# Stage A transposes as identity products in 64x64 quadrants, a bank for each sequence

## The edit

The transposes of prob, q and k become products with the identity (`turned`): for each pair of heads four 64x64 products, one for each sequence and head, 32 for a tile. Sequence b goes to bank b, all eight pairs side by side, so ScalarE copies a bank for each sequence, and `pT` takes four copies of 64x512 instead of eight of 64x256. All of a set is waited for ahead of it and signalled once. The waits of prob's set (with both banks) stand ahead of the last matmul of `qkv` block 1, those of q's ahead of the gate's last matmul, and those of k's behind `attend`. k's set moves from behind `qkv` block 5 to right behind `attend`, and ScalarE copies kT ahead of the second copy of v.

```diff
@@ -454,7 +454,7 @@
                     if live(t):
                         dve.wait_ge(qkv_full, NW * t + b + 1)
                         if b == 0:
-                            need(dve, kt_full, 2 * (t - 2) + 2)
+                            need(dve, kt_full, t - 1)
                         nc.vector.tensor_copy(raw[:, r, b * BANK:(b + 1) * BANK], qkv_bank[b % 3][:]).then_inc(raw_done, 1)
 
                 def reduce(b):
@@ -476,7 +476,7 @@
                         need(dve, sub_done, 2 * (t - 1) + half + 1)
                         nc.vector.tensor_reduce(top, scores, AX.X, ALU.max).then_inc(max_done, 1)
                         dve.wait_ge(max_done, 2 * t + half + 1)
-                        need(dve, pt_full, 2 * (t - 2) + half + 1)
+                        need(dve, pt_full, t - 1)
                         nc.vector.tensor_tensor(
                             prob[:, r, half * BANK:(half + 1) * BANK].rearrange("p (c j m) -> p j c m", j=2, m=SEQ),
                             scores, top.unsqueeze(3).broadcast_to((P, 2, HB // 2, SEQ)),
@@ -654,18 +654,15 @@
                         act.wait_ge(sub_done, 2 * t + half + 1)
                         nc.scalar.activation(part, part, ACT.Exp, scale=float(HD) ** -0.5).then_inc(exp_done, 1)
 
-                def place_probs(half):
+                def place_probs(b):
 
                     t = i - 4
                     if live(t):
-                        src = tr_bank[half][:].rearrange("p (c n) -> p c n", n=P)
-                        act.wait_ge(pt_full, 2 * t + half + 1)
+                        src = tr_bank[b][:].rearrange("p (c n) -> p c n", n=SEQ)
+                        act.wait_ge(pt_full, t + 1)
                         need(act, pv_full, t)
                         for j in range(2):
-                            for b in range(2):
-                                last = nc.scalar.copy(
-                                    pT[b * SEQ:(b + 1) * SEQ, half * 4:half * 4 + 4, j, :],
-                                    src[j * HD:(j + 1) * HD, :, b * SEQ:(b + 1) * SEQ])
+                            last = nc.scalar.copy(pT[b * SEQ:(b + 1) * SEQ, :, j, :], src[j * HD:(j + 1) * HD, :, :])
                         last.then_inc(pT_done, 1)
 
                 def high_o(b):
@@ -711,22 +708,22 @@
                                          accum_out=g_sum[:]).then_inc(gexp_done, 1)
                 t, r = i - 2, (u - 2) % 2
                 if live(t):
-                    for half in range(2):
-                        act.wait_ge(qt_full, 2 * t + half + 1)
-                        need(act, s_full, t - 1)
-                        nc.scalar.activation(qT[:, r, half * 4:half * 4 + 4, :],
-                                             tr_bank[half][:].rearrange("p (c n) -> p c n", n=P), ACT.Identity,
+                    act.wait_ge(qt_full, t + 1)
+                    need(act, s_full, t - 1)
+                    for b in range(2):
+                        nc.scalar.activation(qT[:, r, :, b * SEQ:(b + 1) * SEQ],
+                                             tr_bank[b][:].rearrange("p (c n) -> p c n", n=SEQ), ACT.Identity,
                                              bias=qb, scale=qg).then_inc(qT_done, 1)
                 keep_v(0)
                 high_o(0)
                 high_o(1)
+                if live(t):
+                    act.wait_ge(kt_full, t + 1)
+                    for b in range(2):
+                        nc.scalar.activation(kT[:, r, :, b * SEQ:(b + 1) * SEQ],
+                                             tr_bank[b][:].rearrange("p (c n) -> p c n", n=SEQ), ACT.Identity,
+                                             bias=kb, scale=kg).then_inc(kT_done, 1)
                 keep_v(1)
-                if live(t):
-                    for half in range(2):
-                        act.wait_ge(kt_full, 2 * t + half + 1)
-                        nc.scalar.activation(kT[:, r, half * 4:half * 4 + 4, :],
-                                             tr_bank[half][:].rearrange("p (c n) -> p c n", n=P), ACT.Identity,
-                                             bias=kb, scale=kg).then_inc(kT_done, 1)
 
             over_tiles(act, step)
 
@@ -814,13 +811,44 @@
                                                     pT[seq, c, j, :], start=True, stop=True)
                 last.then_inc(pv_full, 1)
 
-            def four_transposes(i, k, src, full, ready=None):
-                tr_wait(pe, i, k)
-                for c in range(4):
-                    if c == 3 and ready is not None:
-                        ready(i)
-                    last = nc.tensor.transpose(tr_bank[k % 2][:, c * P:(c + 1) * P], src[:, c * P:(c + 1) * P], ident)
+            def turned(src, full):
+
+                for c in range(PAIRS):
+                    for b in range(2):
+                        seq = slice(b * SEQ, (b + 1) * SEQ)
+                        for j in range(2):
+                            part = slice(j * HD, (j + 1) * HD)
+                            last = nc.tensor.matmul(tr_bank[b][part, c * SEQ:(c + 1) * SEQ],
+                                                    src[seq, c * P + j * HD:c * P + (j + 1) * HD],
+                                                    ident[seq, seq], start=True, stop=True)
                 last.then_inc(full, 1)
+
+            def pt_ready(i):
+
+                t = i - 4
+                if live(t):
+                    pe.wait_ge(prob_done, 2 * t + 2)
+                    tr_wait(pe, i, 2)
+                    tr_wait(pe, i, 3)
+                scores_ready(i)
+
+            def qt_ready(i):
+
+                t = i - 2
+                if live(t):
+                    pe.wait_ge(qkn_done, NQK * t + 2)
+                    if isinstance(i, int):
+                        tr_wait(pe, i, 4)
+                    tr_wait(pe, i, 5)
+
+            def kt_ready(i):
+
+                t = i - 2
+                if live(t):
+                    pe.wait_ge(qkn_done, NQK * t + 4)
+                    if isinstance(i, int):
+                        tr_wait(pe, i, 6)
+                    tr_wait(pe, i, 7)
 
             def project(i, u):
 
@@ -858,15 +886,9 @@
                         last = nc.tensor.transpose(tr_bank[1][:, k * P:(k + 1) * P],
                                                    tok[:, (u - 6) % 4, k * P:(k + 1) * P], ident)
                     last.then_inc(gt_full, 1)
-                qkv(i, u, 1)
-                t, r = i - 4, (u - 4) % 2
-                if live(t):
-                    for half in range(2):
-                        pe.wait_ge(prob_done, 2 * t + half + 1)
-                        four_transposes(i, 2 + half, prob[:, r, half * BANK:(half + 1) * BANK], pt_full,
-                                        scores_ready if half else None)
-                else:
-                    scores_ready(i)
+                qkv(i, u, 1, pt_ready)
+                if live(i - 4):
+                    turned(prob[:, (u - 4) % 2, :], pt_full)
                 scores(i, u)
                 qkv(i, u, 2)
                 qkv(i, u, 3)
@@ -876,22 +898,24 @@
                     if isinstance(t, int) and t == 0:
                         pe.wait_ge(wg_in, 32)
                     for k in range(KD):
+                        if k == KD - 1:
+                            qt_ready(i)
                         last = nc.tensor.matmul(logit, tokT[:, k, :], wg_sb[:, k, :], start=k == 0, stop=k == KD - 1)
                     last.then_inc(gate_full, 1)
+                else:
+                    qt_ready(i)
                 t, r = i - 2, (u - 2) % 2
                 if live(t):
-                    for half in range(2):
-                        pe.wait_ge(qkn_done, NQK * t + half + 1)
-                        four_transposes(i, 4 + half, raw[:, r, half * BANK:(half + 1) * BANK], qt_full)
+                    turned(raw[:, r, 0:2 * BANK], qt_full)
                 qkv(i, u, 4, attend_ready)
                 if tail:
                     project(i, u)
                 attend(i, u)
+                if live(t):
+                    kt_ready(i)
+                    pe.nop(nofuse=True)
+                    turned(raw[:, r, 2 * BANK:4 * BANK], kt_full)
                 qkv(i, u, 5)
-                if live(t):
-                    for half in range(2):
-                        pe.wait_ge(qkn_done, NQK * t + 2 + half + 1)
-                        four_transposes(i, 6 + half, raw[:, r, (2 + half) * BANK:(3 + half) * BANK], kt_full)
                 if not tail:
                     project(i, u)
```

## The program it belongs to

```python
# x (128, 64, 256): 128 sequences of 64 rows; H, HD = 16, 64; E, DD = 8, 1024; all float32
shift = silu(t) @ W_ada.T + b_ada
h = _ln(x, ln1_g, ln1_b) + shift
qkv = (h @ Wqkv.T).reshape(b, n, 3, H, HD)
q = _ln(qkv[:, :, 0].transpose(0, 2, 1, 3), qn_g, qn_b)
k = _ln(qkv[:, :, 1].transpose(0, 2, 1, 3), kn_g, kn_b)
v = qkv[:, :, 2].transpose(0, 2, 1, 3)
attn = softmax(einsum('bhnd,bhmd->bhnm', q, k) / sqrt(HD))
o = einsum('bhnm,bhmd->bhnd', attn, v).transpose(0, 2, 1, 3).reshape(b, n, H * HD)
x = x + o @ Wout.T
# then a mixture of experts over all 8192 rows of x: softmax gate, top 1024 rows for each
# of 8 experts, layer norm, fc1, gelu, fc2, weighted scatter-add
...
```

## Where the time went without the edit

| | us |
|---|---|
| measured, median of 3 | 1697.81 (1697.37 to 1700.48) |
| the profiled execution's own time | 1700.06 |
| its span in the profile | 1698.1 |
| TensorE busy | 1584.7 (93%) |
| VectorE busy | 1348.9 (79%) |
| ScalarE busy | 1063.8 (63%) |
| GpSimd busy | 963.3 (57%) |

### Its profile

How to read it: one execution, slowest core, us unless ns; L and a number is a source line. 1 busy time by engine, 2 the same in 40 slices (tenths; PEclk the granted TensorE clock), 3 DMA queues, 4 the chain that set the end, 5 groups by cost and what they waited for, 6 DMA issues and landing times. The chain is left out here.

```text
span 1698.1 us, 49338 instructions
## 1 busy us (share of the span) xinstructions
PE 1584.7 (93%) x17136; PEld 1373.3 (81%) x17136; DVE 1348.9 (79%) x2854; ACT 1063.8 (63%) x2219; POOL 963.3 (57%) x1601
## 2 busy tenths in 40 slices
PE   4999999999999999999999999975549999999998
PEld 3788888888888888888888888865438888888897
DVE  7988988888988989898898888863967567676753
ACT  3777777777777767777777777762006553466453
POOL 5856565655556565655556565542136666766673
PEclk9999999999999999999999999996559999999999
DMA  4001010101101010101101010001202343433332
GB/s 145 20 14 37 27 39 28 39 27 31 35 27 40 27 40 26 40 27 33 33 27 40 27 39 24 21 30 52 79 26 82 70 86 65 95 84 67 55 76 25
DMA packets 56728, 76.75 MB, mean 45 GB/s; under 512 B 8160, under 2 KB 50400, under 8 KB 54496
## 3 DMA queue, kind: packets, MB, share of 16 engines
q1 hardware_dynamic: 44256, 56.92, 10.3%
q0 software_dynamic: 12288, 17.05, 6.3%
HBM read 48.51 MB, written 25.43 MB: 44 GB/s over the span
## 5 line engine op out<-in xcount | busy, mean ns | idle before, releaser
L337 POOL TENSOR_TENSOR prob<-prob,p_inv 128x512 f32<-128x512 f32 x128 | 135.2, 1057 | 395.4 <-DVE p_inv L495 395.4
L769 PE MATMUL bank<-w_hi,h_hi 128*128 128x512 f32 x768 | 330.9, 431 | 6.9 <-POOL w_lo L297 3.2
L769 PE MATMUL bank<-w_lo,h_hi 128*128 128x512 f32 x768 | 306.0, 398 | 0.0
L769 PE MATMUL bank<-w_hi,h_lo 128*128 128x512 f32 x768 | 305.3, 398 | 0.0
L349 POOL TENSOR_TENSOR raw<-raw,rstd 128x512 f32<-128x512 f32 x256 | 262.3, 1056 | 5.0
L666 ACT COPY pT<-bank 64x256 f32<-64x256 f32 x512 | 187.6, 367 | 48.4 <-PE bank L822 42.2
L647 ACT ACTIVATE sq<-raw 128x512 f32<-128x512 f32 x256 | 160.8, 628 | 42.9 <-DVE ss L466 26.1
L458 DVE COPY raw<-bank 128x512 f32<-128x512 f32 x256 | 175.1, 686 | 11.9 <-PE bank L769 9.6
L769 PEld LDWEIGHTS bank<-w_hi,h_hi 128*128 128x128 f32 x768 | 146.0, 190 | 39.3 <-POOL w_lo L297 3.6
L769 PEld LDWEIGHTS bank<-w_hi,h_lo 128*128 128x128 f32 x768 | 145.7, 190 | 34.8
L466 DVE TENSOR_REDUCE ss<-sq 128x8 f32<-128x512 f32 x256 | 166.5, 671 | 0.3 <-ACT sq L647 0.3
(11 more groups left out here) (150 smaller groups left out, 4329.1 us busy)
## 6 DMA issues: line engine op xcount, KB each, us to landing
tokx<-row SPq DMA_DIRECT2D x64, 132.0 KB, 1.8
xs<-in_x SPq DMA_DIRECT2D x64, 128.0 KB, 2.1
xr<-in_x SPq DMA_DIRECT2D x64, 128.0 KB, 2.2
out_x<-tok SPq DMA_DIRECT2D x64, 128.0 KB, 2.0
f_raw<-in_fc1T SPq DMA_DIRECT2D x8, 1024.0 KB
f_raw<-in_fc2T SPq DMA_DIRECT2D x8, 1024.0 KB, 4.9
raw<-in_wqkvT SPq DMA_DIRECT2D x4, 512.0 KB, 5.3
v_sb<-in_wqkvT SPq DMA_DIRECT2D x2, 512.0 KB, 7.3
```

What stands on the lines that cost most here:

```text
L337: nc.gpsimd.tensor_tensor(part, part, p_inv[:, half, :].unsqueeze(2).broadcast_to((P, HB, SEQ)), ALU.mult).then_inc(prob_done, 1)
L769: last = nc.tensor.matmul(qkv_bank[b % 3][:], hh[:, r, k, :], ww[:, k, cut], start=n == 0, stop=n == 3 * KD - 1)
```

## Timing with the edit

The kernel now needs 7.2% more time.

The kernel after takes 1820.19 us (median of 4 runs, 1815.13 to 1826.85) against 1698.55 us before. The ratio is 1.0717, with a 95% interval of 1.068 to 1.0754: slower by 122 us, over twice the forecast of 56 and outside its range.

What follows compares the result with a forecast made beforehand. It took TensorE's stream to bound stage A and summed 0.24 + 0.25 + 0.35 + 0.1 = 0.94 us a step, about 56 us over some 60 full steps, to 1754 us, with a range of 1712 to 1782.

Steps and rivals of the forecast that it cites:

- TensorE sets the pace: Stage A: TensorE busy 399.16 us of 400, so lengthening its stream lengthens every step; smaller copies into pT gain nothing.
- A set of 32 quadrant products costs 0.08 us more than eight transposes: Sets of prob, q and k: 1.02 us each against about 0.94, 0.24 us a step for three.
- A border around q's set, 0.25 us: q's set becomes an island; going from full-array work to quadrants and back costs 0.25 us a step.
- k's set waits 0.3 to 0.4 us for the copies into qT: Behind attend, k's set needs both banks, so both copies of qT: a stall of 0.3 to 0.4 us.
- Prob's set waits 0.1 us for hf: Prob's wait stands ahead of a matmul starting about 618.0, and hf ends at 617.91: another 0.1 us.
- The sum, 0.94 us a step, 56 us in all: Stage A: 0.24 + 0.25 + 0.35 + 0.1 us a step, over some 60 full steps, all on the path.
- these four terms: Per step: three quadrant sets 0.24, q's border 0.25, k's stall 0.35, prob's wait for hf 0.1 us.
- joining the two sets as a gain: Prob's set joins scores, which adds no border between full-array and quadrant work; such a border was priced at 0.25 us.
- The strongest case for the other side: Identity quadrant products issue at 0.7 us a set, waits absorbed: 0.3 us a step saved, 1680 us; faster: chance 0.10.

Runs made afterwards that it cites:

- the two with padding that was left out: The kernel after with 64, then 128 no-operations at the head of TensorE's program, which the compiler left out: 1816.19 and 1810.18 us.

## Review

### Why the prediction was wrong

**The main cause of the measured outcome.** The kernel became 122 us slower (1698.55 to 1820.19 us), in two parts of nearly equal size. The longer stream of TensorE and the waits moved in it cost 1.04 us in a step of 17.29 us, about 60 us. Most of the rest, 0.88 us a step and about 50 us, is TensorE running out of instructions in the burst of prob's set and scores, where a boundary between two blocks of 256 instructions falls late in it. With 24 more products in one step of four of the loop, which moved the boundaries by 98 instructions, the long stalls in the loop were gone and the kernel took 1790.23 us, less in spite of more work. With prob's set put back to transposes they were gone there too and it took 1771.55 us.

**TensorE sets the pace: right.** Before the change it was busy 399 us of 400 in stage A. ScalarE's smaller number of copies (1034.5 us busy instead of 1063.8) gained nothing.

**A set of 32 quadrant products costs 0.08 us more than eight transposes: right in its rate.** All new sets load 64 rows in 1.02 us, as scores and attend did.

**A border around q's set, 0.25 us: right.** The gate and q's set took 1.76 us instead of 1.39, 0.37 more, where the sum had 0.25 + 0.08. The rows that the 0.25 was read from give a little less for the way back from attend: 1.43 us from its start to the second matmul behind it, less 1.02 for the set and 0.23 for a regular matmul, is 0.18. The way in comes on top.

**k's set waits 0.3 to 0.4 us for the copies into qT: nearly right.** From attend's start to that of the next work it took 1.37 us instead of 1.09, 0.28 more. With k's set put back behind block 5 the two undisturbed steps ahead of the loop took 18.11 us instead of 18.33. The kernel took 1799.96 us, 20 us less, but there one of the three stalls also came in only 3 passes of 13.

**Prob's set waits 0.1 us for hf: too small.** Block 1, whose last matmul stands behind this wait, took 1.73 to 2.01 us in the four steps of the loop, 1.85 on average, and 1.60 us in the two steps ahead of the loop: 0.25 us. It is this wait: in all 52 steps of the loop the last weight load of block 1 came 0.11 us after VectorE had signalled the second half of hf.

**The sum, 0.94 us a step, 56 us in all: right for a step without a stall (1.04), and wrong as the whole.** The step that failed is the one that took these four terms for all of the path. It priced a new set by the rate at which scores issues its 64 rows, and set prob's 64 ahead of scores' 64 as if 256 instructions could follow at that rate. In the kernel before no set of quadrant products was longer than 128 instructions, with full-array work on both sides. In the kernel after three of four steps of the loop stopped in the burst or right behind it, with 0.6 to 2.0 us from one start to the next, 0.88 us a step on average. The prediction counted joining the two sets as a gain, by the border that it saves, and had no price for it.

**What was shown, and what stays open.** Shown: the long stalls come with the place of a boundary of 256 instructions. Below, a row is two instructions (a weight load and its matmul), counted from the start of prob's set. With the loop written out they came only at steps where the boundary fell 101 to 130 rows behind that start, and moved by 9 to 10 rows a step; 98 real instructions in the loop removed them from the loop. Shown as well: TensorE was waiting for an instruction packet. All 39 long stalls of the kernel after ended 1.21 to 1.56 us after one had landed (median 1.39). These packets took about 1.0 us each and had started only 0.3 to 1.4 us behind the start of prob's set. Written out, the boundary fell in the same stretch 14 times: in 10 the packet started 0.5 to 0.7 us behind that start and TensorE stalled, in 4 no packet was under way then, the last one had landed at least 2.5 us before the set, and nothing stalled. The sizes fit, as an estimate from these traces: a packet that starts at 0.5 us lets TensorE go on at 0.5 + 1.0 + 1.4 = 2.9 us, while the 128 rows of the burst are issued in two sets of 1.02, or 2.05 us.

Open: why the packet starts so late in these steps, behind the wait that stands ahead of the set. That the wait holds the request back is a guess. Attend and k's set, also 256 instructions but with a wait between them, never stalled. In the loop of the kernel after the boundary fell at most 42 rows into them or at their end, so that alone says nothing; but with the 24 products it fell 105 and 119 rows in, in every pass, and still no gap came.

The Trainium skill bears on this in "Runtime: NRT & Kernel Launch", section "Instruction fetch mechanics": instruction memory is a FIFO refilled in 16 KiB blocks of 256 instructions, and the cost of crossing a block is "mostly hidden". The block size agrees with the period of 128 rows and with the packets (3.88 MB in 237). That the cost is hidden holds here for most boundaries (TensorE crosses about three in a step) and fails, with gaps of 0.6 to 2.1 us, for one late in or right behind a burst of small products; the measurement decides.

**The strongest case for the other side**, sets that issue in 0.7 us, did not come: 1.02 us each.

### What to carry to other kernels

Count TensorE's instructions, not only its rows and columns: 32 float32 products of 64x64 take the 1.02 us of eight transposes but eight times their instructions, and two such sets back to back ran dry here. When a change makes a burst, look in its trace for waits on "issue" inside a group that has no semaphore wait, and at whether they stand at the same instruction in each pass. Before such a change is judged, try it with a few real instructions more or less in the loop, since the place of the block boundaries alone was worth some 46 us here, and check that padding has reached the built program.

### What the runs showed of the hardware

- A loop doesn't make TensorE's instructions free: in 780 us of stage A the kernel before fetched 101 packets of 16 KB and the kernel after 140, about 9 and 14 for each pass of four steps (8 or 9, and 13 to 15), with the packets of all engines.
- Behind a landed packet it took 1.2 to 1.6 us until TensorE went on, longer than the packet's own 1.0 us.
- Written out, the same order of work was 27 us faster than in the loop (1793.02 against 1820.19 us), since TensorE stalled in 10 of 52 steps rather than in 38, although its undisturbed steps took 18.43 to 18.81 us and so were no shorter than the loop's.
- Three builds of the kernel with equal instructions on TensorE (the kernel after and the two with padding that was left out) took 1820.19, 1816.19 and 1810.18 us. Of 13 passes, 13, 10 and 8 had the stall behind row 103, so it isn't certain even at a fixed place.
- Where TensorE waited about 2 us in every step it lost clock as well: with prob's set moved behind block 2 the granted clock fell from 2.4 to 1.2 GHz in 16 stretches of 3.4 us of the loop, some 18 us in all. In the kernels before and after it did not fall between 40 and 1050 us.
- The kernel before lost up to 0.6 us (0.35 on average) between two passes of its loop, ahead of the next pass's first matmul, while its other steps took 17.29 to 17.31 us. Why wasn't looked into.
